# First attention's core by four heads with separate probability sums; last core's scores between the maxima pairs

## The chip, the cores and the metric

The kernel runs on one core of a Trainium2 chip. The metric is the device time of one execution in microseconds (us). The core has TensorE (PE, with its weight loads shown apart as PEld), VectorE (DVE), ScalarE (ACT), GpSimd (POOL) and SyncE (SP, which here only issues DMAs), each with its own instruction stream; they meet through semaphores.

## The reference, cut to what matters

The reference is a stack of four gated cross-attention and feed-forward layers over a residual `x` of 4 x 512 tokens by 512. The change touches the attention of layer 0 and of layer 3, and there only the part between the projections and the output product.

```
def _attn(q, k, v):                       # layer 0: 16 heads of 32
    s = jnp.einsum('bhqd,bhkd->bhqk', q, k) * SCALE
    p = jax.nn.softmax(s, axis=-1)
    return jnp.einsum('bhqk,bhkd->bhqd', p, v)
ctx = _attn(qT, k, v)                     # 496 "main" keys
ctx_dca = _attn(qT, k_dca, v_dca)         # the last 16 keys, own weights, own softmax
ctx = ctx + DCA_WEIGHT * ctx_dca
```

Layer 3 has one softmax over all 512 keys with 32 heads of 16 (`rope = True` in the kernel).

## The kernel before, in words

`attention_core_block` runs once for layer 0 (`rope` false, "first core") and once for layer 3 (`rope` true, "last core"). It goes through 4 batches and in each through groups of `GH` heads: 32 groups of 2 heads in the first core, 32 groups of 4 heads in the last. A group is cut into units: two heads by one tile of 128 keys. A group of the first core has 4 units (`UPG`), one of the last core 8.

Each group passes through these steps. They are written out as one instruction order per engine:

- `scores(m)`: a block of scores, 128 queries by 512 keys of one head, into one of two slots of PSUM (`ac_M`, L1822). VectorE reduces it to a maximum per query (`maximum`, L1970; the first core has a second, short reduction for the 16 extra keys, L1972). A slot is free when it has been reduced. `AHEAD` blocks are made ahead of the main loop, 18 in the first core and 38 in the last; from then on each unit makes two more (`more(n)`).
- `rows(g)` on VectorE (L1983) scales the maxima of a group to 16 bits, `maxima_rows(g)` on TensorE transposes them (L1839), `group_rows(g)` on ScalarE copies them to SBUF (`ac_mrow`, L1942), and SP writes them with `NR` DMAs, one per row, into spare rows of the queries (`QT`, L1739). `NR` is 4 in both cores. `rows_unit` and `at_rows` say after which unit the transposes stand.
- `scores_t(n)` on TensorE (L1851): transposed scores of unit n, with the maximum subtracted by way of those rows. For the first unit of a group it waits for all of its row DMAs. Four banks of PSUM hold two units.
- ScalarE takes the exponential of a unit (128 x 1024) into `ac_PT` (L1951).
- `values(n)` (L1867): probabilities times values, added up over the key tiles in one PSUM bank (`ac_o`). In the first core each head has 64 columns of the values tile `V`: 32 values, a column of ones (masked for the last tile) that gives the sum of the probabilities, and zeros. The 16 extra keys have a product of their own (`Vd`, L1873), also with a mask column. In the last core a head has 32 columns.
- ScalarE copies the results (L1933, L1935), TensorE transposes them back (L1886), VectorE takes the reciprocal of the sum column (L1994) and multiplies (L1996); in the first core it also adds the two softmaxes (L2001). `A` holds a batch and is stored by SP.

GpSimd loads keys, queries and values of the next batch, spreads the values into the padded tile, and prepares the output weights. After that it has nothing to do in the cores.

The main loop on TensorE in the first core is, for each unit n: `scores_t(n + 1)`, `values(n - 1)`, `more(n)`, then the rows or output transposes if due. In the last core, for each pair of units: `scores_t(n + 2)`, `more(n)`, `scores_t(n + 3)`, `values(n + 1)`, `more(n + 1)`, then the transposes.

Of the kernel before, what the change touches and what calls it, by code (L numbers as in the profile page):

```python
# [1649 lines left out]
def attention_core_block(nc, env, w, rope):  # L1650
# [5 lines left out]
    VC = 1024 // H  # L1656
    GH = P // VC
    NG, NP = H // GH, GH // 2
# [5 lines left out]
    PTB = 2 * NP if rope else 3  # L1664
    UPG = TPB * NP
    NMG = GH * TPB
    TG, TU, TM = B * NG, B * NG * UPG, B * NG * NMG
    EARLY = 2 if rope else 0
    AHEAD = 2 * NMG + 2 + 2 * EARLY
    UB = NG * UPG  # L1670
    with ExitStack() as ctx:
        env.count += 1
        sb, ps = tiles_of(nc, ctx, f"ac{env.count}")
        KT, QT, Vc, Vdc = w["KT"] + [sb("KT1", [P, TPB, 16, P], F16)], w["QT"] + [sb("QT1", [P, TPB, 16, P], F16)], \
            w["Vc"], w.get("Vdc")
        V = [sb(f"V{i}", [P, TPB, H, VC]) for i in range(2)]
        Vd = None if rope else [sb(f"Vd{i}", [P, H, VC]) for i in range(2)]
        PT = sb("PT", [P, PTB, 2, S])
        oT = sb("oT", [P, NOUT, S])
        A, tmp = sb("A", [P, TPB, D]), (None if rope else sb("tmp", [P, TPB, GH, HD]))  # L1680
# [4 lines left out]
        psS, psM, po = ps("S", [P, 4, S]), ps("M", [P, 2, S]), ps("o", [P, S])  # L1685
        pd = ps("t", [P, S])
        psT = pd[:].rearrange("p (j q) -> p j q", q=P)
        sem = env.sem
        own, pown = sem("ac_dve"), sem("ac_pool")
        kq_in, v_in, wo_in = ([env.dma_sem("kq_in0"), env.dma_sem("kq_in1")], env.dma_sem("v_in"), env.dma_sem("wo_in"))  # L1690
# [4 lines left out]
        o_ev, oT_done, ot_T, a_done = sem("group_ev"), sem("group_copied"), sem("group_T"), sem("attn_norm")  # L1695
# [12 lines left out]
        def rows_unit(g):  # L1708
            return (g - 1) * UPG - EARLY
        ring, use = {}, []  # L1710
        at_rows = {rows_unit(g): g for g in range(TG) if rows_unit(g) >= 0}
        for m in range(AHEAD):
            use.append(("max", m))
            if m % NMG == 3 and m // NMG >= 1 and rows_unit(m // NMG - 1) < 0:
                use.append(("rows", m // NMG - 1))
        for n in range(TU):
            for m in range(AHEAD + 2 * n, min(TM, AHEAD + 2 * n + 2)):
                use.append(("max", m))
            if n in at_rows:
                use.append(("rows", at_rows[n]))  # L1720
# [10 lines left out]
        def _(sp):  # L1731
            for g in range(TG):
# [9 lines left out]
                if g % NG == 1 and b:  # L1742
                    sp.wait_ge(a_done, b * NG * NOUT)
                    sp.dma_start(w["a_d"][b - 1], A[:]).then_inc(a_out, 16)
            sp.wait_ge(a_done, B * NG * NOUT)
# [4 lines left out]
        def _(pool):  # L1750
# [8 lines left out]
            def load_values(b):  # L1759
                g.dma_start(Vc[:], w["v_d"][b * TPB:(b + 1) * TPB].rearrange("j p d -> p j d")).then_inc(v_in, 16)  # L1760
                if not rope:
                    g.dma_start(Vdc[:], w["vd_d"][b]).then_inc(v_in, 16)

            def spread(b):
                if b:
                    pool.wait_ge(v_in, (16 if rope else 32) * b)
                if b >= 2:
                    pool.wait_ge(pv_done, (b - 1) * UB)
                last = g.tensor_copy(V[b % 2][:, :, :, 0:HD], Vc[:].rearrange("p j (h d) -> p j h d", d=HD))
                if not rope:  # L1770
                    last = g.tensor_copy(Vd[b % 2][:, :, 0:HD], Vdc[:].rearrange("p (h d) -> p h d", d=HD))
                ch.link(last)
                g.sem_inc(v_ready, 1)
            load(1)
            for i in range(2):
                last = g.memset(V[i][:], 0.0)
                if not rope:
                    last = g.memset(Vd[i][:], 0.0)
                ch.link(last)
                if rope:  # L1780
                    last = g.memset(V[i][:, :, :, HD:HD + 1], 1.0)
                else:
                    last = g.memset(V[i][:, 0:TPB - 1, :, HD:HD + 1], 1.0)
                    for tile, m in ((V[i][:, TPB - 1], 0), (Vd[i][:], 1)):
                        last = g.tensor_copy(tile[:, :, HD:HD + 1],
                                             w["mask"][:, m:m + 1].unsqueeze(2).to_broadcast([P, H, 1]))
                ch.link(last)
                if i == 0:
                    spread(0)
                    load_values(1)  # L1790
            spread(1)
            load_values(2)
            for k in range(KD):
                g.dma_start(wo[:], env.ins[w["wo_name"]][k * P:(k + 1) * P, :]).then_inc(wo_in, 16)
                pool.wait_ge(wo_in, 16 * (k + 1))
                ch.link(g.tensor_scalar(wo[:], wo[:], SW, None, ALU.mult))
                ch.link(g.tensor_copy(w["o"][0][:, k, :], wo[:]))
                ch.link(g.tensor_tensor(w["o"][1][:, k, :], wo[:], w["o"][0][:, k, :], ALU.subtract))
            for b in range(2, B):
                pool.wait_ge(sT_done, (b - 1) * UB)  # L1800
                load(b)
                spread(b)
                if b + 1 < B:
                    load_values(b + 1)

        @block.tensor
        def _(pe):
# [6 lines left out]
            def scores(m):  # L1814
                g, j, i = of_maximum(m)
                b = g // NG
                if m % (NG * NMG) == 0 and b:
                    pe.wait_ge(kq_in[b % 2], 32 * ((b + 1) // 2 if b % 2 else b // 2))
# [4 lines left out]
                                 start=True, stop=True).then_inc(s_done, 1)  # L1823

            def maxima_rows(g):
                pe.wait_ge(m_ready, g + 1)
                if rope:
# [4 lines left out]
                    bank = pd[:]  # L1832
# [9 lines left out]
            def scores_t(n):  # L1842
                g, kt, p = of_unit(n)
# [11 lines left out]
            def values(n):  # L1855
# [3 lines left out]
                if n + 1 - NP == b * UB:  # L1859
                    pe.wait_ge(v_ready, b + 1)  # L1860
# [8 lines left out]
                if not rope and kt == TPB - 1:  # L1869
                    if g:  # L1870
                        pe.wait_ge(a_done, g * NOUT)
                    for i in range(2):
                        last = nc.tensor.matmul(pd[i * VC:(i + 1) * VC, :], Vd[b % 2][:, g % NG * GH + i, :],  # L1873
                                                PT[:, n % PTB, i, :], start=True, stop=True)
                last.then_inc(pv_done, NP)

            def group_transposes(g, i):
                pe.wait_ge(o_ev if rope else oT_done, g + 1)
                if rope:
                    if g:  # L1880
                        pe.wait_ge(a_done, g)
                    pe.wait_ge(rows_ev, min(TG, g + 3))
                elif i:
                    pe.wait_ge(a_done, g * NOUT + i)
# [4 lines left out]
            def more(n):  # L1889
                for m in range(AHEAD + 2 * n, min(TM, AHEAD + 2 * n + 2)):  # L1890
                    scores(m)
            for m in range(AHEAD):
                scores(m)
                if m % NMG == 3 and m // NMG >= 1 and rows_unit(m // NMG - 1) < 0:
                    maxima_rows(m // NMG - 1)
            scores_t(0)
            if rope:
                scores_t(1)
                for n in range(0, TU, 2):
                    if n + 2 < TU:  # L1900
                        scores_t(n + 2)
                    more(n)
                    if n + 3 < TU:
                        scores_t(n + 3)
                    values(n + 1)
                    more(n + 1)
                    for k in (n, n + 1):
                        if k in at_rows:
                            maxima_rows(at_rows[k])
                    if n % UPG == 2 and n > UPG:  # L1910
                        group_transposes(n // UPG - 1, 0)
            else:
                for n in range(TU):
                    if n + 1 < TU:
                        scores_t(n + 1)
                    if n:
                        values(n - 1)
                    more(n)
                    if n in at_rows:
                        maxima_rows(at_rows[n])  # L1920
                    if n >= UPG and n % UPG in (1, 2):
                        group_transposes(n // UPG - 1, n % UPG - 1)
                values(TU - 1)
            for i in range(NOUT):
                group_transposes(TG - 1, i)

        @block.scalar
        def _(act):
            def group_out(g):
                act.wait_ge(pv_done, (g + 1) * UPG)  # L1930
                if g:
                    act.wait_ge(ot_T, g * NOUT)
                nc.scalar.activation(oT[:, 0, :], po[:], ACT.Copy).then_inc(o_ev, 1)  # L1933
                if not rope:
                    nc.scalar.activation(oT[:, 1, :], pd[:], ACT.Copy).then_inc(oT_done, 1)  # L1935

            def group_rows(g):
# [3 lines left out]
                bank = pd[:] if rope else psM[:, ring["rows", g][0], :]  # L1941
                nc.scalar.activation(mrow[:, g % 2, :], bank.bitcast(F16)[0:NR, 0:S], ACT.Copy).then_inc(rows_ev, 1)  # L1942
            for g in range(TG):
                if rows_unit(g) < 0:
                    group_rows(g)
            for n in range(TU):
                g, u = divmod(n, UPG)
                act.wait_ge(sT_done, n + 1)
                if n >= PTB:
                    act.wait_ge(pv_done, n - PTB + 1)  # L1950
                nc.scalar.activation(PT[:, n % PTB, :, :], psS[:, 2 * (n % 2):2 * (n % 2) + 2, :], ACT.Exp,  # L1951
                                     scale=SCALE / (SQK * SQK)).then_inc(exp_done, 1)
                if u == 0 and g:
                    group_out(g - 1)
                before = n - (3 if rope else 1)
                if before in at_rows:
# [941 lines left out]
```

## Time and profile before

| what | value |
|---|---|
| median of 3 runs | 3682.23 us (3679.55 to 3683.62) |
| the profiled execution | 3679.52 us, span 3677.7 us |
| busy in the span | PE 71%, DVE 64%, ACT 43%, POOL 27% |
| chain that ended last, largest lines | PE mo_pu L866 2%, PE mo_po L881 1%, DMA mo_up 1%: the last expert layer |
| first core, 228.6 to 607.2 us | 378.6 us; PE 337.0, DVE 233.5, ACT 174.0, POOL 43.5 busy; granted clock 0.96 |
| last core, 2690.4 to 3136.3 us | 445.9 us; PE 377.5, DVE 340.6, ACT 285.3, POOL 37.5 busy; granted clock 0.96 |

The times of the rows are in us from the start of the span. The number in square brackets at the end of a row is the idle time of the engine before the instruction and what ended it. A row with x2 or x4 merges so many instructions. PE instructions are pipelined, so their busy times overlap; the distance between starts tells what they cost.

### The profile page before, as it was taken

Reading aid. Unit: us, or ns where it says so; the run is one execution under the profiler, and the core shown is the slowest. Engines: PE = TensorE matmul, PEld = TensorE weight load, DVE = VectorE, ACT = ScalarE, POOL = GpSimd, SP = SyncE. Lnnn points to the kernel's source line nnn. Section 1 sums busy time; section 2 is a strip of 40 time slices with the busy share of each in tenths; the row PEclk is TensorE's granted clock in tenths of the full one; section 3 lists DMA queues with packets and bytes.
Section 4 is the critical chain, followed back from the end, with each engine's and each line's share of the span. In section 5 each row is a group of like instructions: output and inputs, shape, how many; then the busy total and the mean of one; then the engine's idle time right before and its main releaser. Section 6 shows DMA issues by size and latency. Waiting matters only on the chain. (4 is left out here: it accounts for less than half of the span.)

```text
span 3677.7 us, 45536 instructions
## 1 busy us (share of the span) xinstructions
PE 2622.3 (71%) x13916; PEld 1204.5 (33%) x13916; DVE 2358.2 (64%) x4171; ACT 1590.1 (43%) x2191; POOL 994.7 (27%) x874
## 2 busy tenths in 40 slices
PE   3978998799564375276667479972978888748991
PEld 1532333344231131021112257751522222324760
DVE  6656664555735535698889766656667777455664
ACT  3534543244221134444444245541646666222870
POOL 5760000000000112476667222215640000001434
PEclk9979999799676586598899689995979999859995
DMA  3542101110000000000000167753531100111995
GB/s 130 206 152 75 58 13 58 38 35 23 3 0 9 19 0 0 1 1 0 0 0 0 46 217 238 238 168 106 227 126 70 51 8 13 76 51 61 331 314 162
DMA packets 148632, 305.96 MB, mean 83 GB/s; under 512 B 18323, under 2 KB 65439, under 8 KB 146038
## 3 DMA queue, kind: packets, MB, share of 16 engines
q1 hardware_dynamic: 125542, 223.49, 17.2%
q0 software_dynamic: 22928, 80.49, 6.7%
q8 instruction: 79, 1.29, 0.1%
q14 instruction: 83, 0.68, 0.1%
HBM read 210.34 MB, written 93.32 MB: 83 GB/s over the span
## 5 line engine op out<-in xcount | busy, mean ns | idle before, releaser
L1970 DVE TENSOR_REDUCE ac_nmax<-ac_M 128x1 f32<-128x512 f32 (+1 forms) x768 | 496.4, 680 | 214.8 <-PE ac_M L1822 213.1
L1951 ACT ACTIVATE ac_PT<-ac_S 128x1024 f32<-128x1024 f32 x384 | 386.1, 1017 | 184.8 <-PE ac_S L1851 182.3
L2700 PE MATMUL sc_y<-sc_hc,ident 128*128 128x512 f32 x512 | 294.1, 659 | 140.9 <-POOL sc_hc L2676 140.5
L2676 POOL TENSOR_TENSOR sc_hc<-sc_h,sc_cs 128x512 f32<-128x512 f32 x256 | 324.2, 1267 | 174.1 <-DVE sc_h L2778 170.2
L2778 DVE TENSOR_TENSOR_SCAN sc_h<-sc_dA,sc_dB 128x512 f32<-128x512 f32 x256 | 309.9, 1212 | 9.7 <-ACT sc_dA L2738 9.7
L1867 PE MATMUL ac_o<-ac_PT,ac_V 128*32 128x512 f32 (+1 forms) x1536 | 276.9, 614 | 1.0 <-ACT ac_PT L1951 0.8
L2738 ACT ACTIVATE sc_dA<-sc_dl,sc_A 128x512 f32<-128x512 f32 x256 | 176.4, 690 | 177.3 <-DVE sc_h L2778 177.3
L2700 PEld LDWEIGHTS sc_y<-sc_hc,ident 128*128 128x128 f32 x512 | 79.6, 193 | 333.5 <-POOL sc_hc L2676 330.4
L2770 DVE TENSOR_TENSOR sc_dB<-ss_du,sc_b 128x512 f32<-128x512 f32 x256 | 168.5, 659 | 15.8 <-PE sc_b L2690 15.8
L1822 PE MATMUL ac_M<-KT,QT 64*128 64x512 f16 (+1 forms) x384 | 133.5, 421 | 41.8 <-DVE ac_nmax L1970 28.6
L813 POOL DMA_INDIRECT mo_g<-normalised,mo_cur x112 | 146.3, 1306 | 61.4 <-POOL mo_cur L809 44.3
L2352 POOL TENSOR_TENSOR f_o<-f_o,f_bias 128x512 f16<-128x512 f32 x16 | 20.6, 1289 | 519.8 <-DVE f_o L2401 519.8
L966 DVE SCALAR_TENSOR_TENSOR mo_up16l<-mo_up,mo_up16h 128x1408 f16<-128x1408 f32 (+1 forms) x80 | 117.1, 1465 | 63.9 <-ACT mo_up16h L910 63.7
L602 PE MATMUL ex_po<-ex_dn,ex_midh 128*128 128x512 f16 x384 | 139.0, 387 | 10.3 <-DVE ex_acc L666 10.3
L866 PE MATMUL mo_pu<-mo_y16h,mo_up16h 128*128 128x256 f16 (+1 forms) x832 | 127.9, 277 | 21.2 <-DVE mo_mid L980 10.7
L1822 PE MATMUL ac_M<-ac_KT,ac_QT 64*128 64x512 f16 (+1 forms) x384 | 117.8, 386 | 30.6 <-DVE ac_nmax L1970 28.3
L656 DVE SCALAR_TENSOR_TENSOR ex_midl<-ex_mid,ex_midh 128x512 f16<-128x512 f32 x80 | 55.2, 692 | 127.7 <-ACT ex_midh L549 127.7
L973 DVE SCALAR_TENSOR_TENSOR mo_dn16l<-mo_dn,mo_dn16h 128x1024 f16<-128x1024 f32 x80 | 83.0, 1062 | 74.8 <-ACT mo_dn16h L917 74.7
L866 PE MATMUL mo_pu<-mo_y16h,mo_up16l 128*128 128x256 f16 (+1 forms) x832 | 126.7, 275 | 0.0
L866 PE MATMUL mo_pu<-mo_y16l,mo_up16h 128*128 128x256 f16 (+1 forms) x832 | 126.6, 275 | 0.0
L1386 PE MATMUL ap_t<-ident,ap_y 128*128 128x128 f32 x128 | 20.4, 284 | 148.1 <-DVE ap_y L1572 148.1
L602 PE MATMUL ex_po<-ex_dn,ex_midl 128*128 128x512 f16 x320 | 124.3, 389 | 0.0
(482 smaller groups left out, 5866.1 us busy)
## 6 DMA issues: line engine op xcount, KB each, us to landing
slot_results<-mo_o SPq DMA_DIRECT2D x56, 512.0 KB, 4.0
mo_up<-in_w_gate SPq DMA_DIRECT2D x24, 704.0 KB, 5.5
mo_up<-in_w_up SPq DMA_DIRECT2D x24, 704.0 KB, 6.9
keys_t<-ap_kto SPq DMA_DIRECT2D x32, 512.0 KB, 2.6
queries_t<-ap_qto SPq DMA_DIRECT2D x32, 512.0 KB, 2.7
mo_up<-in_exp_up SPq DMA_DIRECT2D x32, 512.0 KB, 6.4
mo_dn<-in_exp_down SPq DMA_DIRECT2D x32, 512.0 KB, 7.2
mo_dn<-in_w_down SPq DMA_DIRECT2D x24, 512.0 KB, 7.3
```

What stands on the lines that cost most here:

```text
L602: last = nc.tensor.matmul(po[j][:], (mid_h, mid_l)[a][0:n, tb % 2, c, j * P:(j + 1) * P], dn16[w][h][0:n, c, :], start=(i == 0), stop=(i = ...
L813: pool.indirect_dma_start(g[:, w, h, :], None, rows, bass.IndirectOffsetOnAxis(cur[:, w, h:h + 1], 0)).then_inc(g_in[w], 16)
L866: last = nc.tensor.matmul(pu[q][0:n, j, :], up16[h][:, w, j, k, c * P:c * P + n], y16[a][:, w, k, :], start=(i == 0), stop=(i == len(passe ...
L1822: nc.tensor.matmul(psM[:, slot, :], QT[b % 2][base:base + n, j, c, :], KT[b % 2][base:base + n, :, c, :], start=True, stop=True).then_inc( ...
L1867: last = nc.tensor.matmul(po[r * VC:(r + 1) * VC, :], V[b % 2][:, kt, g % NG * GH + r, :], PT[:, m % PTB, i, :], start=(kt == 0), stop=(kt ...
L1951: nc.scalar.activation(PT[:, n % PTB, :, :], psS[:, 2 * (n % 2):2 * (n % 2) + 2, :], ACT.Exp, scale=SCALE / (SQK * SQK)).then_inc(exp_done, 1)
L1970: last = v.tensor_reduce(out[:, :, 0], sc[:, 0:MAIN], AX.X, ALU.max)
L2676: nc.gpsimd.tensor_tensor(hc[:, m % RC, :], h[:, m % RH, :], cs[:, n % 2, :], ALU.mult).then_inc(hc_done, 1)
L2700: nc.tensor.matmul(py[:, c, :], env.id32[:], hc[:, m % RC, :], start=(n == 0), stop=(n == NS - 1)).then_inc(y_mm, 1)
L2738: nc.scalar.activation(dA[:, m % RA, :], dl[:, c, :], ACT.Exp, scale=A[:, c, n:n + 1]).then_inc(dA_done, 1)
L2770: nc.vector.tensor_tensor(dB[:, m % RB, :], at(du, b * KD + c), pb[:], ALU.mult).then_inc(dB_done, 1)
L2778: nc.vector.tensor_tensor_scan(h[:, m % RH, :], dA[:, m % RA, :], dB[:, m % RB, :], 0.0, ALU.mult, ALU.add).then_inc(h_done, 1)
```

## The change

In the first core `GH` becomes 4 and `VC` 32, so there are 16 groups of 4 heads with 8 units each. The values tile has no column of ones any more: values are used as they are loaded, in two buffers, and `spread` is gone. The sums of the probabilities are made apart: GpSimd adds the exponentials of the key tiles 0, 1 and 2 (`partial_sums`, four additions of 128 x 1024 a group), and TensorE multiplies the result with a ones column and the last tile with a two-column mask (`sums`, 16 matmul instructions a group). The sums are copied and transposed like the outputs (`turned(g, 2)`), `inverse` takes both reciprocals at once, and the addition of the two softmaxes moves to GpSimd (`combine`). `NR` is 8. The loop now goes by pairs of units in both cores.

In the last core the order in a pair becomes `more(n)`, `scores_t(n + 2)`, `scores_t(n + 3)`, `more(n + 1)`, `values(n + 1)`. `AHEAD` becomes 26 in the first core and 30 in the last, and the rows of group g are transposed at the end of the pair that begins with unit 8g - `LEAD`.

```
-    GH = P // VC
-    NG, NP = H // GH, GH // 2
+    VC, GH, NP = 32, 4, 2
+    NG = H // GH
...
-    PTB = 2 * NP if rope else 3
+    PTB = 4 if rope else 6
...
-    EARLY = 2 if rope else 0
-    AHEAD = 2 * NMG + 2 + 2 * EARLY
+    LEAD = 6 if rope else 4
+    AHEAD = NMG + 2 + 2 * LEAD
...
-        def rows_unit(g):
-            return (g - 1) * UPG - EARLY
+        at_rows = {g * UPG - LEAD: g for g in range(1, TG)}
...
+            def partial_sums(G, kt):
+                for p in range(NP):
+                    n = G * UPG + kt * NP + p
+                    pool.wait_ge(exp_done, n + 1)
+                    if kt == 1:
+                        if G:
+                            pool.wait_ge(sum_mm, G)
+                        first = PT[:, (n - NP) % PTB]
+                    else:
+                        pool.wait_ge(p_added, G * 2 * NP + p + 1)
+                        first = psum3[:, p]
+                    g.tensor_tensor(psum3[:, p], first, PT[:, n % PTB], ALU.add).then_inc(p_added, 1)
+
+            def combine(G):
+                pool.wait_ge(b_done, G + 1)
...
+                g.tensor_tensor(av, av, tmp[:], ALU.add).then_inc(a_sum, 1)
...
+                for G in range(TG):
...
+                    partial_sums(G, 1)
+                    partial_sums(G, 2)
+                    if G:
+                        combine(G - 1)
+                combine(TG - 1)
...
+            def sums(g):
...
+                pe.wait_ge(d_ev, g + 1)
+                pe.wait_ge(p_added, (g + 1) * 2 * NP)
+                for r in range(GH):
+                    nc.tensor.matmul(px[r * VC:(r + 1) * VC, :], ones[:], psum3[:, r // 2, r % 2, :], start=True, stop=False)
+                for r in range(GH):
+                    n = g * UPG + (TPB - 1) * NP + r // 2
+                    last = nc.tensor.matmul(px[r * VC:(r + 1) * VC, :], which[:], PT[:, n % PTB, r % 2, :], start=False,
+                                            stop=True)
+                last.then_inc(sum_mm, 1)
...
+            scores_t(0)
+            scores_t(1)
+            for n in range(0, TU, 2):
+                g, s = n // UPG, n % UPG // 2
+                if rope:
                     more(n)
+                    scores_t(n + 2)
+                    scores_t(n + 3)
+                    more(n + 1)
+                    values(n + 1)
+                else:
+                    scores_t(n + 2)
+                    scores_t(n + 3)
+                    if g and s == 3:
+                        turned(g - 1, 1)
+                    more(n)
                     values(n + 1)
                     more(n + 1)
...
+                if n in at_rows:
+                    maxima_rows(at_rows[n])
+                if g and rope and s == 2:
+                    turned(g - 1, 0)
+                if g and not rope:
+                    if s == 0:
+                        sums(g - 1)
+                    elif s < 3:
+                        turned(g - 1, 2 if s == 1 else 0)
...
+            def inverse(g):
+                dve.wait_ge(ot_T, 3 * g + 1)
+                if g:
+                    dve.wait_ge(b_done, g)
+                v.reciprocal(rec[:], t4[:, :, :, 0:NOUT]).then_inc(inv_done, 1)
```

In the pair with s = 3 VectorE multiplies the second output (`normed(g - 1, 1)`) before the maxima of the pair; `normed(g - 1, 0)` stands behind those of the pair with s = 2, and `inverse(g - 1)` behind those of s = 1.

## Rows read from the trace of the kernel before

**Rows 1.** Timeline of TensorE at the start of the first core (start us, us).

```profile
228.63 1.01 PE L1822 MATMUL ac_M<-KT,QT 128*128 128x512 f16 x2 [4.52 <-PEq L1299]
...
232.97 1.28 PE L1822 MATMUL ac_M<-KT,QT 128*128 128x512 f16 x2 [0.18 <-DVE ac_nmax L1972]
...
247.41 1.89 PE L1851 MATMUL ac_S<-QT,KT 128*128 128x512 f16 x4 [5.14 <-DMA QT<-ac_mrow]
```

**Rows 2.** Timeline of one settled group of the first core.

```profile
401.12 0.38 PE L1839 MATMUL ac_M<-ident,ac_mx 128*4 128x128 f16 x4 [0.72 <-DVE ac_nmax L1972]
401.44 0.61 PE L1851 MATMUL ac_S<-ac_QT,ac_KT 128*128 128x512 f16 x2
...
401.97 1.08 PE L1867 MATMUL ac_o<-ac_PT,ac_V 128*64 128x512 f32 x4
...
402.99 0.60 PE L1822 MATMUL ac_M<-ac_KT,ac_QT 128*128 128x512 f16 x2
...
403.43 0.60 PE L1886 MATMUL ac_t<-ident,ac_oT 128*128 128x128 f32 x4
...
403.86 0.59 PE L1851 MATMUL ac_S<-ac_QT,ac_KT 128*128 128x512 f16 x2
...
408.78 1.08 PE L1867 MATMUL ac_o<-ac_PT,ac_V 128*64 128x512 f32 x4
...
410.65 0.60 PE L1822 MATMUL ac_M<-KT,QT 128*128 128x512 f16 x2
...
411.08 0.67 DVE L1970 TENSOR_REDUCE ac_nmax<-ac_M 128x1 f32<-128x496 f32 x1 [1.34 <-PE ac_M L1822]
...
411.98 0.38 PE L1839 MATMUL ac_M<-ident,ac_mx 128*4 128x128 f16 x4 [0.72 <-DVE ac_nmax L1972]
...
412.64 0.57 ACT L1942 ACTIVATE ac_mrow<-ac_M 4x512 f16<-4x512 f16 x1
```

**Rows 3.** Timeline of one pair of units in the last core.

```profile
2908.33 0.39 PE L1822 MATMUL ac_M<-KT,QT 64*128 64x512 f16 x2
...
2910.10 0.39 PE L1822 MATMUL ac_M<-KT,QT 64*128 64x512 f16 x1 [0.21 <-DVE ac_nmax L1970]
...
2910.64 1.06 PE L1867 MATMUL ac_o<-ac_PT,ac_V 128*32 128x512 f32 x8
...
2911.63 0.39 PE L1822 MATMUL ac_M<-KT,QT 64*128 64x512 f16 x2
```

**Rows 4.** Timeline of the first core: third group's first scores, last group's rows, end.

```profile
270.79 0.60 PE L1851 MATMUL ac_S<-QT,KT 128*128 128x512 f16 x2 [0.23 <-DMA QT<-ac_mrow]
...
587.51 0.57 ACT L1942 ACTIVATE ac_mrow<-ac_M 4x512 f16<-4x512 f16 x1
...
588.11 2.40 SPq L1739 DMA_DIRECT2D ac_QT<-ac_mrow  x4
...
591.59 0.60 PE L1851 MATMUL ac_S<-ac_QT,ac_KT 128*128 128x512 f16 x2 [1.52 <-DMA ac_QT<-ac_mrow]
...
607.23 0.33 SPq L1746 DMA_DIRECT2D attended<-ac_A  x1
```

**Rows 5.** Groups of instructions by line and shape, GpSimd over the span (xcount, busy us, mean ns).

```profile
L2488 POOL TENSOR_TENSOR ss_du<-ss_delta,ss_u 128x1024 f32<-128x1024 f32 x8 | 18.7, 2342 | 215.6 <-DVE ss_delta L2621 215.6
```

**Rows 6.** Timeline of VectorE and GpSimd at two places of the first layer.

```profile
79.00 1.22 DVE L1572 TENSOR_SCALAR ap_y<-x_res,lnm,rstd 128x512 f32<-128x512 f32 x1
...
79.89 1.34 POOL L1554 TENSOR_TENSOR stq<-ap_qf,stq 128x512 f16<-128x512 f32 x1
...
242.32 2.26 DVE L1983 TENSOR_SCALAR ac_mx<-ac_nmax 128x16 f16<-128x16 f32 x1
...
243.58 0.97 POOL L1778 MEMSET ac_Vd<- 128x1024 f32 x1
```

**Rows 7.** Timeline of TensorE in the first core: an idle spell at a new batch.

```profile
350.54 1.03 PE L1851 MATMUL ac_S<-ac_QT,ac_KT 128*128 128x512 f16 x2 [3.56 <-DMA ac_QT<-ac_mrow]
```

**Rows 8.** Windows: stretch, its length, busy PE, PEld, DVE, ACT, POOL, granted clock, DMA.

```profile
350.20:353.60 3.40, 3.06 (x7) 0.56 (x8) 0.00 (x0) 1.02 (x1) 0.00 (x0) 0.51 0.88 366
```

More of the change, by code:

```diff
@@ L1706, in of_unit, with maxima_of, loads @@
             return g, u // NP, u % NP
-        def rows_unit(g):
-            return (g - 1) * UPG - EARLY
+        def maxima_of(n):
+            return range(AHEAD + 2 * n, min(TM, AHEAD + 2 * n + 2))
+        def loads(b):
+            return (b + 1) // 2 if b % 2 else b // 2
+        at_rows = {g * UPG - LEAD: g for g in range(1, TG)}
         ring, use = {}, []
-        at_rows = {rows_unit(g): g for g in range(TG) if rows_unit(g) >= 0}
         for m in range(AHEAD):
             use.append(("max", m))
[L1714 to L1718, printed above, removed]
+            if m == NMG + 3:
+                use.append(("rows", 0))
+        for n in range(0, TU, 2):
+            use += [("max", m) for m in maxima_of(n)] + [("max", m) for m in maxima_of(n + 1)]
             if n in at_rows:
@@ L1731, in _ @@
         def _(sp):
+            whole = a_done if rope else a_sum
             for g in range(TG):
@@ L1772, in spread @@
-                ch.link(last)
+                ch.link(g.tensor_copy(V[b % 2][:, :, :, 0:HD], Vc[:].rearrange("p j (h d) -> p j h d", d=HD)))
                 g.sem_inc(v_ready, 1)
-            load(1)
[L1775 to L1790, printed above, removed]
@@ L1823, in scores, with more @@
                                  start=True, stop=True).then_inc(s_done, 1)
+            def more(n):
+                for m in maxima_of(n):
+                    scores(m)
             def maxima_rows(g):
@@ L1887, in group_transposes @@
                 last.then_inc(ot_T, 1)
[L1889 to L1891 removed]
             for m in range(AHEAD):
                 scores(m)
[L1894 to L1895 removed]
+                if m == NMG + 3:
+                    maxima_rows(0)
             scores_t(0)
[L1897 to L1901, printed above, removed]
[L1902 to L1904 removed]
+            scores_t(1)
@@ L1906, in _ @@
                     more(n + 1)
[L1907 to L1911, printed above, removed]
-            else:
[L1913 to L1923, printed above, removed]
@@ L2015, in attention_output_block @@
+            if rope:
+                normed(TG - 1, 0)
+            else:
+                inverse(TG - 1)
+                for i in range(2):
+                    normed(TG - 1, i)
 def attention_output_block(nc, env, w):
```

230 lines of the change are left out of this document (149 added, 81 removed).

## The prediction

> **What bounds the kernel now.** The page comes first, and it misleads if one stops there: no engine is busy all the time, and the chain that ended last lies in the last expert layer, which the change doesn't touch. So I went on to the two stretches that it does touch: the first attention's core, from its first scores at 228.6 us [rows 1] to the store of its last batch at 607.2 us [rows 4], and the last one's. For each I read the timeline of one settled stretch, then the list of waits.
>
> In the first core, two groups of two heads take 21.72 us: the row transposes start at 401.12 and again at 411.98, so 10.86 us a group, and the same spacing holds from the third group on nearly to the end. The reader should add up the starts of TensorE's work [rows 2]. The transposed scores of a unit (two heads, 128 keys) take 0.53 us (401.44 to 401.97), its values 1.02 (to 402.99), two score blocks for the maxima 0.44 (to 403.43), four transposes 0.43 (to 403.86), the row transposes 0.32. Values together with the 16 extra keys take 1.87 (408.78 to 410.65), so the latter cost 0.85. For four heads: 8 x 1.99 = 15.9, plus 2 x 0.85, 4 x 0.43 and 2 x 0.32, together 20.0. The other 1.7 are two idle spells before the row transposes, waiting for VectorE. TensorE bounds this core. VectorE has slack: the long reduction of a score block takes 0.67 us (at 411.08) and the short one runs in its tail, so 16 blocks are 10.7 of the 21.7, and the small work on the outputs leaves room.
>
> In the last core TensorE and VectorE wait for each other [rows 3]. From one pair of maxima blocks (2908.33) to the next (2911.63) are 3.30 us: 1.77 until the last block of the second pair may start, 0.54 for it and the scores beside it, 0.99 for the values. Four of these make a group of four heads, 13.2 us.
>
> **The change, part by part: first core.** Four heads now share the four 32-column slots of one PSUM tile.
>
> Values: eight instructions for four heads now take what four took for two. The last core already has this shape: eight in 0.99 us. So 4 x 0.99 = 4.0 a group in place of 8.2. The extra keys: one such bundle, 1.0 in place of 1.7. Transposes: three sets (1.3) in place of four. Rows: one set, 0.3. New: two bundles of ones and mask products, 2.0 if they run side by side like the last core's values; 4.0 if they took turns, which nothing in rows 3 suggests. Scores and maxima stay at 8 x 0.97 = 7.8. Sum 16.3 us of TensorE work for four heads, 3.7 less than before.
>
> Small waits come back. `more(n)` and `more(n + 1)` each issue two blocks into two slots, so the second block waits about 0.2 us for VectorE in three places; the row transposes wait 0.7 as today; one more comes from the port, below. Walking one group step by step gives 18.4 us, if nothing else waits.
>
> GpSimd: four adds of 128x1024 and one of half that a group. The same add takes 2.34 us elsewhere [rows 5], so 9.4 + 1.2 = 10.6 us of GpSimd, under 18. They start when the previous sums are multiplied (end of the first of four double steps) and must be done a whole group later: hidden. Taking the final addition off VectorE saves it 0.4 us a group of two heads, in its slack. If GpSimd took 1.8 times as long it would bind.
>
> VectorE's one small TENSOR_SCALAR a group (`rows`, L1983) is another matter. At 242.32 it took 2.26 us for 16 elements a partition while GpSimd worked, and ended with the second of two back-to-back fills (243.58 + 0.97) [rows 6]. At 79.00 another waited behind a GpSimd product (there it took 1.22), but got in at its end, since it was done at 80.22 and the next product, started at 79.89, lasts until 81.23. In the walk it comes 1.2 us before the end of an add, and costs 0.8 on TensorE; it could cost nothing, or, if it waits for all four adds, 5.9. I take 0.8, as the products are nearest to the new adds. The Trainium skill's page "SBUF — State Buffer", section "Who interferes with whom", says that such an operation and a GpSimd one lock each other out for a whole instruction; by it the wait is at most one add, and the sum is as above. The case at 242.32 went beyond that.
>
> **What speaks against the change: the row transfers.** The maxima of a group go back into the queries as rows: transposes, a ScalarE copy, then one SP DMA per row. The next group's first `scores_t` waits for all. Before, that core has four DMAs and three units of work between. After, `NR` is 8, and `at_rows` has `LEAD = 4`: rows at the end of the double step n = 8g - 4, and `scores_t(8g)` is the first instruction of the next one, n + 2. Between them stands one set of transposes, 0.43 us. What has to pass: 1.23 us from the row transposes' start to the copy's end (411.98 to 412.64 + 0.57) [rows 2]; then the DMAs. In the undisturbed case at the end of the core [rows 4] the copy ends at 588.08 and the scores start at 591.59: 3.51 us for four, issued every 0.61. For eight, 3.51 + 4 x 0.61 = 5.95. So TensorE stands still for 1.23 + 5.95 - 0.32 - 0.43 = 6.4 us in each group. Nothing is queued ahead of the wait that could fill it, and behind it stand the maxima on which the next rows depend, so the loop can't catch up. 18.4 + 6.4 = 24.9 us, above the 21.7 of now.
>
> The Trainium skill's page "DMA: Bandwidth & Descriptors", section "Rules for kernel authors", says to issue a DMA early and wait late, and to coalesce small ones; the change does neither here. Its section on the anatomy of a DMA has a fixed cost of about 2.0 us where rows 4 leave 1.7 for the last; by it the group would take 0.3 more.
>
> The clock: in the stretch after a 3.56 us idle spell the granted clock was 0.51, the lower level (1.2 GHz), for 3.4 us [rows 7, 8]. Before, that happened only at the start and once at a load of a new batch. Now every group has an idle spell of 6.4 us. If such a stretch lies wholly on work it costs 1.7 us, if on idle time nothing; I take 1.3. A group takes 26.2 us, between 24.1 (no port wait, no clock loss) and 26.8.
>
> Sum for the first core. Start: 26 blocks ahead instead of 18 at 1.46 us a pair [rows 1] end at 248.5; the eight row DMAs run against the load of the next batch, which held the first ones up (5.14 us idle before 247.41), so the first `scores_t` comes at 255 rather than 247.4. The first group without sums and transposes takes about 22 more: the second group of four starts at 277; in the kernel before the corresponding start is 270.79 [rows 4]. Then 14 groups x 26.2 = 367, and 3 for two batch loads that hold up row DMAs: 647. From there to the end: the last group's own work without maxima, 15, and the tail, where sums, copy, three sets of transposes, reciprocal, products and the GpSimd add follow each other, 9.5: 671. Against 607.2 that is +64 us.
>
> **Last core.** The scores for both units now stand between the maxima pairs, so they fill TensorE's wait: 1.77 + 0.22 + 0.99 = 2.98 in place of 3.30. But the row transposes (0.32), the output transposes (0.43) and the VectorE work behind them (0.3), which today hide in that wait, now follow the values directly and add to the path: 4 x 2.98 + 1.1 = 13.0 to 13.2. Gain 0.1 a group, 3 us in all. `AHEAD` falls from 38 to 30, so the loop starts some 8 x 0.7 = 5.6 us earlier (a block took 1.46 / 2 in rows 1) and does two more double steps with maxima, +1.8. Row DMAs: `LEAD = 6` leaves one double step, some 4 us of cover plus 0.6 of slack, for 1.23 + 3.51: just hidden; where it isn't (the last group, +2, and after two batch loads, 0 to 8, I take 4) it costs. Net -1 us, between -10 and +12.
>
> Together +63. The profiled execution took 3679.5 us (span 3677.7), 2.7 below the median of 3682.2; on the median: 3745.
>
> **Rivals.**
> The forecast, a row wait of about 6 us in each group: chance 0.74, 3713 to 3775 us.
> Starvation: VectorE's small operation waits for all four GpSimd adds (as at 242.32), which delays the maxima and so the rows by 4.7 us more a group: 15 x 4.7 = 70, about 3815. Chance 0.10; the products at 79.00 speak against it.
> The other side: the row wait is hidden or much shorter (the eight DMAs landing together, or my reading of where the rows are due being off). Then a group takes 18.4: from 277 - 6, 14 x 18.4 and 24 come to 553, so -54 us: about 3627. It decides at a row wait of some 2.5 us: below that faster. Chance 0.11; for it speaks only that many DMAs are in flight at once; against it the steady 0.61 us between issues.
> Gain and wait cancel within 0.2% (7 us, about what a measurement can tell): 0.05.
>
> Range: 3705 to 3795 leaves out starvation's centre and the faster case, some 0.2. Faster 0.11, same 0.04, slower 0.85.
>
> **What would show it.** Right: in the first core's waits, TensorE `ac_S` waiting for the DMA `QT<-ac_mrow` some 15 times by about 6 us; groups 25 to 27 us apart; eight value instructions in 1.0 us; granted clock well below 1 there; GpSimd adds of 2.3 us; L1983's counterpart at 1 to 2 us. The last core as long as before within 10 us. Wrong: group spacing of 18 us with no DMA wait, or VectorE operations of 6 us and more.

## The result, and the profile after

The changed kernel takes 3766.2 us (median of 4 runs, 3763.6 to 3770.4) against 3680.9 for the kernel before beside it: ratio 1.0232, 95% interval 1.0214 to 1.0250. The forecast was 3745 and slower, range 3705 to 3795. The profiled execution has a span of 3762.8 us (before 3677.7), a mean granted clock of 0.846 (before 0.863), and these shares on its page:

```profile
PE 2590.2 (69%) x14044; PEld 1197.8 (32%) x14044; DVE 2350.0 (62%) x4043; ACT 1573.8 (42%) x2159; POOL 1145.2 (30%) x940
```

Where the 85 us are, from the first score block to the last batch's store: the first core takes 457.8 us (227.98 to 685.8), before 378.6, so +79.2; the last core takes 452.9 (2765.7 to 3218.6), before 445.9, so +7.0. All that lies outside of the two is 1 us shorter.

The timeline of one settled group of the first core in the changed kernel (start us, us, engine, line, operation; in brackets the idle time before it and what ended it), which answers to [rows 2]:

```profile
379.47 1.06 PE L1924 MATMUL ac_o<-ac_PT,ac_Vc 128*32 128x512 f32 x8
380.47 0.61 PE L1870 MATMUL ac_M<-ac_KT,ac_QT 128*128 128x512 f16 x2
...
381.80 0.38 PE L1891 MATMUL ac_M<-ident,ac_mx 128*8 128x128 f16 x4 [0.72 <-DVE ac_nmax L2065]
382.11 0.66 PE L1963 MATMUL ac_x<-ident,ac_oT 128*128 128x128 f32 x4
382.22 0.59 ACT L2023 ACTIVATE ac_mrow<-ac_M 8x512 f16<-8x512 f16 x1 [2.69 <-PE ac_M L1891]
382.83 4.84 SPq L1752 DMA_DIRECT2D ac_QT<-ac_mrow  x8
388.72 1.89 PE L1905 MATMUL ac_S<-ac_QT,ac_KT 128*128 128x512 f16 x4 [5.95 <-DMA ac_QT<-ac_mrow]
...
398.72 1.06 PE L1943 MATMUL ac_x<-ac_psum,ac_ones 128*32 128x512 f32 x8
399.61 1.04 PE L1946 MATMUL ac_x<-ac_PT,ac_which 128*32 128x512 f32 x8
400.82 4.68 POOL L1809 TENSOR_TENSOR ac_psum<-ac_PT 128x1024 f32<-128x1024 f32 x2 [7.23 <-PE ac_x L1946]
404.08 1.47 DVE L2076 TENSOR_SCALAR ac_mx<-ac_nmax 128x32 f16<-128x32 f32 x1
405.46 4.67 POOL L1809 TENSOR_TENSOR ac_psum<-ac_psum,ac_PT 128x1024 f32<-128x1024 f32 x2
406.26 0.39 PE L1870 MATMUL ac_M<-ac_KT,ac_QT 128*128 128x512 f16 x1 [1.01 <-DVE ac_nmax L2065]
408.91 0.38 PE L1891 MATMUL ac_M<-ident,ac_mx 128*8 128x128 f16 x4 [0.72 <-DVE ac_nmax L2065]
```

A group takes 408.91 - 381.80 = 27.1 us, where two groups of two heads took 21.7. The small work did become cheaper: eight value products for four heads stand 1.00 us apart from what follows (379.47 to 380.47), and the two new bundles take 1.9 (398.72 to 400.58, where the next scores start). What costs is the line at 388.72. The copy of the rows ends at 382.81, SP issues eight transfers in 4.84 us, and the first transposed scores start 5.91 us after the copy's end, with TensorE idle for 5.95.

The windows over the same stretch, in the columns of [rows 8]:

```profile
388.70:392.20 3.50, 3.48 (x10) 1.61 (x10) 0.65 (x2) 1.94 (x2) 0.00 (x0) 0.50 0.00 0
392.20:396.00 3.80, 3.80 (x22) 1.07 (x22) 1.98 (x7) 0.89 (x2) 1.27 (x1) 0.76 0.42 172
396.00:408.90 12.90, 10.96 (x67) 3.08 (x65) 10.20 (x29) 6.48 (x8) 8.08 (x4) 1.00 0.08 32
```

The granted clock is 0.50 (1.2 GHz) for the first 3.5 us of work, 0.76 on the mean of the next 3.8, and 1.00 (2.4 GHz) in the second half of the group. At 388.72 four matmuls take 1.89 us which take 1.04 at 400.58.

The start of the core holds a second stall, which the forecast didn't have:

```profile
266.77 1.48 POOL L1792 TENSOR_SCALAR ac_wo<-ac_wo 128x512 f32<-128x512 f32 x1 [2.48 <-DMA ac_wo<-in_Wo]
270.25 4.63 POOL L1809 TENSOR_TENSOR ac_psum<-ac_PT 128x1024 f32<-128x1024 f32 x2
272.70 1.02 ACT L2041 ACTIVATE ac_PT<-ac_S 128x1024 f32<-128x1024 f32 x1 [14.06 <-POOL ac_psum L1809]
276.51 4.84 SPq L1752 DMA_DIRECT2D QT<-ac_mrow  x8
282.43 1.89 PE L1905 MATMUL ac_S<-QT,KT 128*128 128x512 f16 x4 [18.72 <-DMA QT<-ac_mrow]
```

GpSimd prepares the output weights (four fetches, each followed by a wait and three operations) before its first addition of probabilities. Until that addition ScalarE may not overwrite the probabilities: its `exp` waits 14.06 us, the copy of the rows stands behind it in ScalarE's queue, and TensorE waits 18.7 us for rows that were transposed long before.

The last core, in the changed kernel's timeline (it answers to [rows 3]). A double step is one pass of TensorE's loop, over two units, from one `more(n)` to the next:

```profile
2868.83 0.39 PE L1870 MATMUL ac_M<-KT,QT 64*128 64x512 f16 x2
2869.06 0.59 PE L1905 MATMUL ac_S<-QT,KT 64*128 64x512 f16 x4
...
2871.91 0.40 PE L1870 MATMUL ac_M<-ac_KT,ac_QT 64*128 64x512 f16 x2
...
2874.88 0.39 PE L1891 MATMUL ac_x<-ident,ac_mx 128*4 128x128 f16 x4
2875.20 0.39 PE L1870 MATMUL ac_M<-ac_KT,ac_QT 64*128 64x512 f16 x2
...
2878.28 0.66 PE L1963 MATMUL ac_x<-ident,ac_oT 128*128 128x128 f32 x4
2878.87 0.39 PE L1870 MATMUL ac_M<-ac_KT,ac_QT 64*128 64x512 f16 x2
```

A double step without extras is 3.08 us (2868.83 to 2871.91), before 3.30. But the row transposes stand between values and maxima for 0.32 us, the output transposes for 0.59, and VectorE's work on their result delays the next maxima. From 2868.83 to the same place of the next group (2882.26) are 13.43 us. Before, the row transposes at 2905.35 came again at 2918.63, so 13.28 us.

### The profile page after: what moved, and what is told of

The parts are those of the page before. It is cut to its first block and busy times, and to the rows that moved or that the text cites. A ratio compares the mean times of both kernels' runs of the same rounds, so it can differ in the third digit from the quotient of the medians.

```text
span 3762.8 us, 45683 instructions
## 1 busy us (share of the span) xinstructions
PE 2590.2 (69%) x14044; PEld 1197.8 (32%) x14044; DVE 2350.0 (62%) x4043; ACT 1573.8 (42%) x2159; POOL 1145.2 (30%) x940
## 5 line engine op out<-in xcount | busy, mean ns | idle before, releaser
L2041 ACT ACTIVATE ac_PT<-ac_S 128x1024 f32<-128x1024 f32 x384 | 373.0, 1023 | 262.1 <-PE ac_S L1905 245.3
L2886 DVE TENSOR_TENSOR_SCAN sc_h<-sc_dA,sc_dB 128x512 f32<-128x512 f32 x256 | 319.4, 1250 | 9.7 <-ACT sc_dA L2846 9.7
L2878 DVE TENSOR_TENSOR sc_dB<-ss_du,sc_b 128x512 f32<-128x512 f32 x256 | 177.8, 696 | 15.8 <-PE sc_b L2798 15.8
L866 PE MATMUL mo_pu<-mo_y16h,mo_up16h 128*128 128x256 f16 (+1 forms) x832 | 127.6, 277 | 26.2 <-DVE mo_up16l L966 11.9
L1924 PE MATMUL ac_o<-ac_PT,ac_V 128*32 128x512 f32 x1024 | 138.6, 614 | 0.1
L809 POOL COPY mo_cur<-step_token 128x2 int32 (+1 forms) x56 | 17.4, 311 | 393.4 <-PE mo_yT L851 265.7
L1905 PE MATMUL ac_S<-QT,KT 64*128 64x512 f16 (+1 forms) x384 | 81.8, 411 | 64.0 <-DMA QT<-ac_mrow 62.0
```

The costliest lines, as they stand in the source:

```text
L866: last = nc.tensor.matmul(pu[q][0:n, j, :], up16[h][:, w, j, k, c * P:c * P + n], y16[a][:, w, k, :], start=(i == 0), stop=(i == len(passe ...
L1924: last = nc.tensor.matmul(po[r * VC:(r + 1) * VC, :], V[b % 2][:, kt, g % NG * GH + r, :], PT[:, m % PTB, i, :], start=(kt == 0), stop=(kt ...
L2878: nc.vector.tensor_tensor(dB[:, m % RB, :], at(du, b * KD + c), pb[:], ALU.mult).then_inc(dB_done, 1)
L2886: nc.vector.tensor_tensor_scan(h[:, m % RH, :], dA[:, m % RA, :], dB[:, m % RB, :], 0.0, ALU.mult, ALU.add).then_inc(h_done, 1)
```

## The experiments

Each edit is made to the changed kernel, unless its title says otherwise; ratios are to the kernel before on the same chip.

**e1_lead8: the rows two double steps earlier.**

```diff
-    LEAD = 6 if rope else 4
+    LEAD = 6 if rope else 8
```

`AHEAD` follows `LEAD`, so 34 score blocks are made ahead in place of 26: the rows can't be transposed before their maxima are there. `LEAD` counts units, so from 4 to 8 are two double steps.

> The changed kernel with the row transposes of the first core one double step and a half earlier (LEAD 8 in place of 4 there, 34 score blocks ahead in place of 26). Row-wait theory: the 5.95 us idle spell before a group's first scores and the lower clock behind it go, so a group takes 27.2 - 5.95 - 1.8 = some 19.5 us, 14 groups give 108 us, and the time is about 3660 (3650 to 3672). Rival, the added work of TensorE, GpSimd or the port wait sets the group: spacing stays at 25 us or more, 3740 or more.

Measured: 3640.1 us, ratio 0.9891 (0.9876 to 0.9907), so 126 us under the change, and 1.1% faster than before. The timeline of a settled group:

```profile
379.34 0.22 PE L1891 MATMUL ac_M<-ident,ac_mx 128*8 128x128 f16 x1
381.20 1.04 PE L1905 MATMUL ac_S<-ac_QT,ac_KT 128*128 128x512 f16 x4
...
382.45 4.84 SPq L1752 DMA_DIRECT2D ac_QT<-ac_mrow  x8
...
388.36 1.04 PE L1905 MATMUL ac_S<-ac_QT,ac_KT 128*128 128x512 f16 x4
...
393.53 0.17 DVE L2076 TENSOR_SCALAR ac_mx<-ac_nmax 128x32 f16<-128x32 f32 x1
397.23 0.22 PE L1891 MATMUL ac_M<-ident,ac_mx 128*8 128x128 f16 x1
```

The transfers are no quicker: eight are still issued in 4.84 us, and the scores that need them (388.36) come 5.9 us after the copy's end. But TensorE has work in that time. A group is 17.9 us (379.34 to 397.23), the granted clock of 378 to 396 us is 1.00, and the first core takes 332.5 us. The whole loss of the change, and more, hangs on where the rows stand. The time is 10 us below the range expected for this run (3650 to 3672): a group lost 9.3 us and not 7.7, because more than the 1.8 us taken for the clock goes with the wait (e8_busy), and because VectorE's small operation at 393.53 now meets no addition on GpSimd. TensorE still waits for row transfers at two loads of a new batch, 3.76 us (at 351.41) and 3.52 (at 427.56), and 1.91 for the last group's.

**e6_lead6: the rows one double step earlier.**

```diff
-    LEAD = 6 if rope else 4
+    LEAD = 6 if rope else 6
```

> The change with the first core's maxima rows one double step earlier (LEAD 6 instead of 4 in the first core), the last core as changed. Theory (the idle wait for the rows' transfers and the lower clock behind it are the whole loss, and the wait is hidden in proportion to the work put in front of it): one double step more is about 4.0 us of TensorE work, so of the 5.95 us idle some 1.9 stay; group 27.2 - 4.0 (idle) - about 2.5 (clock, where the stall is now shorter) = 19.8 to 20.7 us; first core 16 groups x 7 shorter = 112 us less: 3655 to 3675. That would be under the kernel before (3682), as the break-even of 2.5 us of wait says. Rival (the clock falls whenever there is any idle time in a group): group 23 us, about 3705.

Measured: 3674.0 us, ratio 0.9984 (0.9974 to 0.9995), at the upper end of the theory's 3655 to 3675. About 2.55 us of idle time stay in each group, not 1.9, and the trace shows the clock's share by itself, since the same wait was followed by either level:

```profile
403.34 1.89 PE L1905 MATMUL ac_S<-ac_QT,ac_KT 128*128 128x512 f16 x4 [2.54 <-DMA ac_QT<-ac_mrow]
...
424.73 1.04 PE L1905 MATMUL ac_S<-QT,KT 128*128 128x512 f16 x4 [2.55 <-DMA QT<-ac_mrow]
```

and in windows, from row transposes to row transposes:

```profile
396.41:417.80 21.39, 18.06 (x105) 6.23 (x106) 12.88 (x37) 9.83 (x12) 10.58 (x6) 0.92 0.01 1
417.80:437.76 19.96, 16.62 (x104) 5.59 (x105) 12.88 (x37) 9.83 (x12) 13.35 (x10) 1.00 0.34 133
```

The group in which the clock fell is 1.4 us longer than the one in which it stayed at 1.00. Of the ten waits of 2.54 to 2.58 us in this core five were followed by slow matmuls (1.69 to 1.89 us for four) and five by fast ones (1.04).

**e2_merge: one transfer for the two rows of a head, four in place of eight.**

```diff
-                    for o in range(NOUT):
-                        row = base + 3 * HD + o
-                        sp.dma_start(QT[b % 2][row:row + 1, :, c, :],
-                                     mrow[i * NOUT + o:i * NOUT + o + 1, g % 2, :].rearrange("p (j q) -> p j q", q=P)
-                                     ).then_inc(row_in[g % 2], 16)
+                    row = base + 3 * HD
+                    sp.dma_start(QT[b % 2][row:row + NOUT, :, c, :],
+                                 mrow[i * NOUT:(i + 1) * NOUT, g % 2, :].rearrange("p (j q) -> p j q", q=P)
+                                 ).then_inc(row_in[g % 2], 16)
```

The two waits count `GH` transfers in place of `NR`.

> The changed kernel with the two rows of a head written by one DMA, so 4 row DMAs a group in place of 8 in the first core. If the wait is the issue of one DMA after the other (0.61 us each): the idle spell falls from 5.95 to 3.5 us, 15 x 2.44 = 37 us less, 3729, and down to 3705 if less time falls to the lower clock. Rival, the wait is mostly a fixed time that all DMAs of a group share: 3760 or more.

Measured: 3721.6 us, ratio 1.0110 (1.0095 to 1.0126).

```profile
420.61 0.59 ACT L2022 ACTIVATE ac_mrow<-ac_M 8x512 f16<-8x512 f16 x1 [2.68 <-PE ac_M L1890]
421.22 2.62 SPq L1751 DMA_DIRECT2D ac_QT<-ac_mrow  x4
424.93 1.89 PE L1904 MATMUL ac_S<-ac_QT,ac_KT 128*128 128x512 f16 x4 [3.77 <-DMA ac_QT<-ac_mrow]
```

From the copy's end to the scores are 3.73 us in place of 5.91: half the issues save 2.2 us, and the group falls from 27.2 to 24.0 (400.90 to 424.93), so by 3.2. The surplus of 1.0 is the clock, as this run's windows show:

```profile
424.90:428.40 3.50, 3.47 (x11) 1.61 (x12) 0.63 (x2) 1.94 (x2) 0.00 (x0) 0.52 0.00 0
428.40:432.00 3.60, 3.53 (x24) 1.01 (x23) 2.71 (x9) 1.62 (x3) 1.28 (x1) 1.00 0.00 0
```

Behind the shorter wait the clock is low for the first 3.5 us (0.52) and back at 1.00 in the next 3.6, where the change has 0.76 over 3.8: 0.9 us less lost there.

**e8_busy: the wait as long, but TensorE at work in it.**

```diff
+                if n >= 2:
+                    pe.wait_ge(exp_done, n - 1)
                 if n % UPG == 0:
+                    if g and not rope:
+                        c, base, k = chunk(g, 0)
+                        for _ in range(24):
+                            nc.tensor.matmul(psS[:, 2 * (n % 2), :], KT[b % 2][base:base + k, kt, c, :],
+                                             KT[b % 2][base:base + k, :, c, :], start=True, stop=True)
                     pe.wait_ge(row_in[g % 2], 16 * NR * (g // 2 + 1))
-                if n >= 2:
-                    pe.wait_ge(exp_done, n - 1)
```

> The change as it was made, with 24 matmuls of 128x512 more in the first core at the head of each group but the first, in front of the wait for the maxima rows' transfers: TensorE multiplies a key chunk by itself into the bank that the group's first scores_t then overwrites, so that it works (24 x 0.22 = 5.2 us) where it stood idle for 5.95 us. The output is the same; the wait for the transfer is as long. Theory (2.6 to 3.5 us of each group's 27.2 are the lower granted clock behind the idle time, by the difference of 9.35 to e1_lead8's groups less the 5.9 idle): granted clock 1.00 throughout, group 23.7 to 24.7 us, 15 groups x 3 = 45 us less: 3715 to 3730. Rival (the lower clock falls where VectorE and ScalarE set the pace anyway, and the rest is their own delay behind the wait): clock 1.00 too, but group 26.5 to 27.5, 3755 to 3770, and then adding work costs what it saves.

Measured: 3729.4 us, ratio 1.0126 (1.0109 to 1.0143): 37 us under the change for 360 matmuls more.

```profile
397.22 0.38 PE L1891 MATMUL ac_M<-ident,ac_mx 128*8 128x128 f16 x4 [0.72 <-DVE ac_nmax L2070]
398.03 5.34 PE L1905 MATMUL ac_S<-ac_KT 128*128 128x512 f16 x24
404.19 1.04 PE L1910 MATMUL ac_S<-ac_QT,ac_KT 128*128 128x512 f16 x4 [0.82 <-DMA ac_QT<-ac_mrow]
416.99 1.46 DVE L2081 TENSOR_SCALAR ac_mx<-ac_nmax 128x32 f16<-128x32 f32 x1
421.82 0.38 PE L1891 MATMUL ac_M<-ident,ac_mx 128*8 128x128 f16 x4 [0.72 <-DVE ac_nmax L2070]
```

```profile
397.22:421.82 24.60, 21.83 (x129) 7.92 (x130) 14.02 (x37) 9.89 (x12) 10.57 (x6) 1.00 0.00 1
```

The rows arrive as late as ever: 6.97 us from the row transposes to the scores (397.22 to 404.19), as in the change (408.91 to 415.88). The granted clock stays at 1.00, and a group takes 24.6 us. So 27.2 - 24.6 = 2.6 us of the change's group are the lower clock. Besides the matmuls the edit only puts the wait for ScalarE's `exp` before the one for the rows, and both had to be passed anyway; the last core, where this order is new too, is as long as in the change (452.2 us, 452.9 there). What stays between 24.6 and e1_lead8's 17.9 are the wait, 5.9 without the clock, and about 0.8 more. The small VectorE operation takes 1.46 us here and in the change, and 0.17 in e1_lead8, where it comes when GpSimd does nothing.

**e3_wo: output weights behind the additions of groups 1 to 4.** GpSimd fetches one chunk of the weights at a time and folds it behind `combine`.

```diff
-                output_weights()
+                fetch_weights(0)
...
                     if G:
                         combine(G - 1)
+                    if 1 <= G <= KD:
+                        output_weights([G - 1], False)
+                        if G < KD:
+                            fetch_weights(G)
```

> The changed kernel with GpSimd's four pieces of output-weight work moved from before its first additions to behind those of groups 1 to 4. The first group's exponentials then don't wait for additions queued behind that work: the one idle spell of 18.7 us falls to about 6, so 13 us less, about 3753. Rival, that spell comes from the first row DMAs running against the load of the next batch: no difference, 3766.

Measured: 3756.7 us, ratio 1.0207 (1.0192 to 1.0223), so 9.5 under the change. The spell of 18.7 us fell to 6.55. TensorE's second group follows the first by 21.6 us (248.31 to 269.94) in place of 32.5 (249.91 to 282.43); the later groups are as they were, 376.35 us from there to the last group's first scores (376.24 in the change).

**e4_last_only: the first core of before, the last core of the change.** The function of the kernel before is kept under another name and called for layer 0.

```diff
-            attention_core_block(nc, env, w, rope)
+            (attention_core_block if rope else attention_core_block_old)(nc, env, w, rope)
```

> The first core of the kernel before and the last core of the changed one. By the two traces the last core alone became 6.9 us longer (445.9 to 452.8): 3688, ratio 1.002 to the kernel before. Rival, the forecast of a gain of 1 us there: 3680.

Measured: 3688.8 us (median of 11 runs), ratio 1.0017 (1.0007 to 1.0027): 6 us slower. In the trace the first core takes 378.4 us, as before, and the last 453.8. The last core of the change, its new order and its shorter `AHEAD` together, is a small loss by itself.

**e5_fill: e1_lead8, and the last core's small transposes in front of `more(n + 1)`.**

```diff
                 if rope:
                     more(n)
                     scores_t(n + 2)
                     scores_t(n + 3)
+                    if n in at_rows:
+                        maxima_rows(at_rows[n])
+                    if g and s == 2:
+                        turned(g - 1, 0)
                     more(n + 1)
                     values(n + 1)
```

They no longer follow the values there, and VectorE does its products for the output between the two maxima pairs.

> As e1_lead8 (first core's rows two double steps earlier), and in the last core the transposes of the maxima rows and of the outputs go in front of the two scores_t of a double step's successor on TensorE, so that they fill the time in which TensorE waits for VectorE and ScalarE. Theory (TensorE's extra small operations behind the values are what makes the last core's double step with extras longer): group 13.4 -> about 12.4 us, 32 groups, 30 us less: about 3610. Rival (VectorE bounds the last core's double steps, so what TensorE does in its waits is free already): no gain, 3635 to 3645; or a loss, if the transposes then hold up the next scores: above 3645.

Measured: 3610.7 us, ratio 0.9817 (0.9801 to 0.9834), 29 under e1_lead8.

```profile
2869.91 0.39 PE L1891 MATMUL ac_x<-ident,ac_mx 128*4 128x128 f16 x4
2870.34 0.39 PE L1870 MATMUL ac_M<-KT,QT 64*128 64x512 f16 x1
2870.93 0.39 PE L1870 MATMUL ac_M<-KT,QT 64*128 64x512 f16 x1 [0.21 <-DVE ac_nmax L2065]
2871.25 1.07 PE L1924 MATMUL ac_o<-ac_PT,ac_V 128*32 128x512 f32 x8
2872.25 0.39 PE L1870 MATMUL ac_M<-KT,QT 64*128 64x512 f16 x2
...
2882.25 0.38 PE L1891 MATMUL ac_x<-ident,ac_mx 128*4 128x128 f16 x4
```

The transposes (2869.91) end before VectorE gives up the next bank, so the double step is as long with them as without, and a group takes 12.34 us (2869.91 to 2882.25) in place of 13.43. What the move on TensorE and the one on VectorE gave was not taken apart. In the traces the last core alone falls from 454.0 to 419.4 us. The change made the gap and left it empty.

**e7_best: all of these together**, with `LEAD = 8` in both cores, merged transfers, late output weights and the fill of e5_fill.

> All that seemed to help, together: rows of the maxima two double steps earlier in the first core and one in the last, one transfer per head for its two rows, output weights fetched and folded behind the additions of groups 1 to 4, and the last core's small transposes in front of the next scores. Theory: the time of e5_fill, less about 10 for the early wait of ScalarE behind GpSimd's output weights, less 4 to 8 for the waits behind batch loads in both cores: 3590 to 3600 if e5_fill is at 3610, about 3622 if e5_fill is at 3640. Rival (once the wait is hidden nothing of these is on the path): the time of e5_fill within 4 us.

Measured: 3585.5 us (3583.4 to 3592.9), ratio 0.9745 (0.9728 to 0.9761): 2.6% faster than the kernel before, 181 us faster than the change. The first core takes 318.3 us, the last 415.2. It is 5 us below the theory's lower end. Against e5_fill the first core is 12.9 us shorter and the last 4.2; 11.4 of the 12.9 are gained before the third group's row transposes (274.86, 286.49 in e5_fill), where the output weights stood in the way (e3_wo). How the rest divides between the merged transfers and the earlier rows was not taken apart.

## Why the prediction was right, step by step

**The row transfers (the step that decided).** Right as a mechanism and in size: 5.95 us from copy to scores were forecast, 5.91 measured; TensorE idle 6.4 forecast, 5.95 measured. TensorE was idle for less because the output transposes keep it busy for 0.66 us to their end, where 0.43 were counted, and because the copy ended 1.01 us after the row transposes' start and not 1.23. e1_lead8 and e6_lead6 change only the cover of the transfers (with the score blocks made ahead that this needs) and e2_merge only their number, and they move the time by 126, 92 and 45 us. Idle time and group length go together: 5.95 and 27.1; 3.8 and 24.0; 2.55 and 20.0 or 21.4; about 0.1 and 17.9. The break-even was put at a wait of about 2.5 us; at 2.55 (e6_lead6) the kernel is 8 us faster than before. The 2.0 us that the prediction quotes from the Trainium skill's page "DMA: Bandwidth & Descriptors" stand in its section "Anatomy of one DMA — SWDGE (gpsimd) path", for DMAs that GpSimd issues; SP issues these. Measured are 5.91 - 7 x 0.61 = 1.6 us for the last of the eight, so the 0.3 us more did not come.

**TensorE's work.** Right. The group without row waits was walked at 18.4 with 0.8 for the port (VectorE's small operation waiting for an addition on GpSimd), so 17.6 without; e1_lead8's is 17.9 without a port wait, against 21.7 before. The separate sums were a good trade, bought with a bad place of the rows.

**The clock.** The term that was mis-sized: 1.3 us a group forecast, 2.6 measured (e8_busy). The bound of 1.7 came from a stretch of 3.4 us at the lower level [rows 8]; here it lasts longer. So a group of 27.2 us lies above the bounds put on it, 24.1 to 26.8 (and the upper one is 24.9 + 1.7 = 26.6 by its own terms). The wait is 0.5 us shorter than forecast, TensorE's work 0.3 longer and the clock costs 1.3 more; that makes the 1.0. In the windows of the change 0.50 x 3.5 = 1.75 us are lost in the first stretch and 0.24 x 3.8 = 0.9 in the second, together 2.65, which is what e8_busy gives back.

**The port.** About 0.8 taken, and about 0.8 is what the other terms leave; in the timeline of the change TensorE waits 1.01 us at 406.26 where it otherwise waits 0.2. No run takes this wait away alone. No starvation: of the change's small operations the usual one takes 1.46 us, the longest 2.24, less than one addition of 2.36. At 404.08 it waits for an addition that ends at 405.50, and gets in although the next one starts at 405.46. That it waits for the addition is inferred from these times and from the 0.17 us it takes in e1_lead8 beside an idle GpSimd. So the rival at 3815 falls. By the Trainium skill's page "SBUF — State Buffer", section "Who interferes with whom", whichever of two such operations was issued first keeps the other out for its whole instruction; the trace agrees, with a wait of at most one addition.

**The start.** A miss: the forecast had the second group's scores at 277; they came at 282.4. The first ones came earlier than forecast (249.9, not 255), which hid 5 us of a larger miss: from there to the second group are 32.5 us, not 22, because GpSimd's output weights held up its additions, those ScalarE, and ScalarE the rows. The prediction costed the additions as hidden by their sum, 10.6 us under 18, and didn't ask what stands ahead of the first of them in GpSimd's queue. Mending it gave 9.5 us (e3_wo).

**The sum of the first core.** +79 in place of +64. Of the 15 us, 5 are the start. Another 6 are the 14 groups, 376.2 us (282.43 to 658.67) in place of 370, although a settled one is 27.2 and not 26.2, since the first four (25.9 to 27.0) and the last (24.5, with no maxima left to make) are shorter. About 3 are the end: 27.1 in place of 24.5. The remaining 1 is the core's earlier beginning.

**The last core.** Forecast -1, bounds -10 and +12; measured +7.0 in the trace, +6 in e4_last_only. The mechanism was right: the scores fill the gap, the extras fall on the path. Each size was a little off: 3.08 a double step, not 2.98, and 0.59 for the output transposes, not 0.43. That makes the group 13.43, above the 13.0 to 13.2 of the forecast. The forecast also set out from four pairs of 3.30, 13.2, where the trace before has 13.28. The last group's row wait of 2 was 1.89. The waits behind batch loads were there too:

```profile
2896.59 1.03 PE L1905 MATMUL ac_S<-ac_QT,ac_KT 64*128 64x512 f16 x4 [3.90 <-DMA ac_QT<-ac_mrow]
```

This is one of two such waits in the last core, 3.9 and 3.5 us long, together near the upper end of the 0 to 8 allowed.

Together, 15 us of the first core and 8 of the last, less 1 outside of both, are the 22 by which the forecast lay below the measured difference, within its range.

## What to carry to other kernels

When a loop's groups are made larger, count what must pass between the last producer of a group and the first consumer of the next, transfers by their number, and compare it with the instructions that stand between the two in the waiting engine's own order; here eight transfers behind one wait, with only one set of transposes between them and it, turned a 3.8 us gain a group into a 5.4 us loss, and one constant turned it back. A gap opened by a new order is worth something only when the small work is moved into it. And before a task is called hidden by its sum, look at what stands ahead of its first instance in the queue.

## What the runs showed of the hardware

- After 5.95 us of idle time the lower clock outlasted the first 3.5 us of work and cost 2.6 us in a group of 27.2. It didn't fall when TensorE multiplied something in that time, 24 matmuls of 128x512 in 5.34 us with the result thrown away (e8_busy), and that made the kernel 37 us faster.
- After 2.5 us of idle time either level followed, in the same kernel and loop, each in five of ten cases: 1.89 us for four matmuls at 403.34, 1.04 at 424.73 (e6_lead6). The longer kind of group cost 1.4 us more.
- Eight transfers of one row each, within SBUF and issued by SP, start 0.61 us apart, and the last one was waited for until 1.6 us after its issue; with two rows each, four took 2.62 us to issue (eight 4.84), and saved the whole difference of 2.2 us.
